# Weight statistics and ternary quantization moved from ScalarE and GpSimd to VectorE

## What was changed

In the sum pass, |w| is formed on VectorE as max(-w, w) with an accumulated sum, and 3 tiles are recorded behind each of the 32 layer-norm tiles in place of 47 in a block ahead of each half. In the quantization pass, VectorE compares w with the two thresholds (each result times 2) and adds the two and -2; the store waits for VectorE in place of GpSimd. GpSimd keeps the additions of the sums. The f32 staging tile of the layer norm gets two slots, each with its own wait for the matmuls that read it.

```diff
--- before.py
+++ after.py
@@ -224,17 +224,19 @@
             stg = wstg[:, slot * 1024:(slot + 1) * 1024]
             waits = []
             if idx >= 2:
-                waits.append(("sP0", p0b_abs[idx - 2]))
+                waits.append(("vV", p0b_abs[idx - 2]))
             ld = b.dma("scalar", f"qA{slot}", mk("dma_start", out=stg, in_=w3_tile(m, j)),
                        waits=waits)
             aw = [(f"qA{slot}", ld)]
             if idx >= 2:
                 aw.append(("gC", 2 * (idx - 2) + 2))
-            b.op("scalar", mk("activation", p0_scrap, stg[:, 0:512], Act.Abs,
+            b.op("vector", mk("scalar_tensor_tensor", p0_scrap, stg[:, 0:512], -1.0,
+                              stg[:, 0:512], Alu.mult, Alu.max,
                               accum_out=svec[:, 20 + slot:21 + slot]),
-                 inc="sP0", waits=aw)
-            ab = b.op("scalar", mk("activation", p0_scrap, stg[:, 512:1024], Act.Abs,
-                                   accum_out=svec[:, 22 + slot:23 + slot]), inc="sP0")
+                 inc="vV", waits=aw)
+            ab = b.op("vector", mk("scalar_tensor_tensor", p0_scrap, stg[:, 512:1024], -1.0,
+                                   stg[:, 512:1024], Alu.mult, Alu.max,
+                                   accum_out=svec[:, 22 + slot:23 + slot]), inc="vV")
             p0b_abs.append(ab)
             p0b_tiles_done[0] += 1
             n -= 1
@@ -246,7 +248,7 @@
             idx = p0b_emitted[0]
             m = idx // 32
             slot = idx % 2
-            aw0 = [("sP0", p0b_abs[idx])]
+            aw0 = [("vV", p0b_abs[idx])]
             if idx == 0:
                 aw0.append(("vV", e_init_v))
             b.op("gpsimd", mk("tensor_add", wacc[:, m:m + 1], wacc[:, m:m + 1],
@@ -289,26 +291,25 @@
             m, j = divmod(idx, 32)
             slot = idx % 2
             stg = wstg[:, slot * 1024:(slot + 1) * 1024]
-            lw = [("sP0", p0b_abs[95])]
+            lw = [("vV", p0b_abs[95])]
             if idx >= 2:
-                lw.append(("sP0", p0c_state["signB"][idx - 2]))
+                lw.append(("vV", p0c_state["signB"][idx - 2]))
             ld = b.dma("scalar", f"qA{slot}", mk("dma_start", out=stg, in_=w3_tile(m, j)), waits=lw)
             wA = [(f"qA{slot}", ld), ("vV", scale_ready[m])]
-            if idx >= 1:
-                wA.append(("gC", p0c_state["comb"][idx - 1]))
             qv = qout[slot] if m < 2 else qout[slot].bitcast(F16)
-            b.op("scalar", mk("sign", sgA[:, :], stg, bias=tcols[:, 6 + m:7 + m]),
-                 inc="sP0", waits=wA)
-            vB = b.op("scalar", mk("sign", sgB[:, :], stg, bias=tcols[:, 3 + m:4 + m]), inc="sP0")
+            b.op("vector", mk("tensor_scalar", sgA[:, :], stg, tcols[:, 3 + m:4 + m], 2.0,
+                              Alu.is_gt, Alu.mult), inc="vV", waits=wA)
+            vB = b.op("vector", mk("tensor_scalar", sgB[:, :], stg, tcols[:, 6 + m:7 + m], 2.0,
+                                   Alu.is_ge, Alu.mult), inc="vV")
             p0c_state["signB"][idx] = vB
-            wC = [("sP0", vB)]
+            wC = []
             if len(p0c_state["st"][slot]) >= 1:
                 wC.append((f"qAS{slot}", p0c_state["st"][slot][-1]))
-            vC = b.op("gpsimd", mk("tensor_add", qv, sgA[:, :], sgB[:, :]),
-                      inc="gC", waits=wC)
+            vC = b.op("vector", mk("scalar_tensor_tensor", qv, sgA[:, :], -2.0, sgB[:, :],
+                                   Alu.add, Alu.add), inc="vV", waits=wC)
             p0c_state["comb"][idx] = vC
             st = b.dma("scalar", f"qAS{slot}", mk("dma_start", out=s3_tile(m, j), in_=qv),
-                       waits=[("gC", vC)])
+                       waits=[("vV", vC)])
             p0c_state["st"][slot].append(st)
             p0c_state["i"] += 1
             n -= 1
@@ -319,6 +320,7 @@
     e_ln_store = {0: [], 1: []}
     e_norm_done = {}
     e_lnsum_mm = [None]
+    e_lnsum_slot = {0: None, 1: None}
     for g in range(2):
         mu_dst = mu1[:, 0:16] if g == 0 else mur2[:, 0:16]
         r_dst = r1c[:, 0:16] if g == 0 else mur2[:, 16:32]
@@ -344,7 +346,6 @@
         ev_ve = b.op("vector", mk("reciprocal", musq[:, 0:16], svec[:, 0:16]), inc="vV")
         es = b.op("scalar", mk("activation", r_dst, musq[:, 0:16], Act.Sqrt),
                   inc="sC", waits=[("vV", ev_ve)])
-        p0b_tiles_chunk(47)
         first = True
         for _ in range(2):
             b.op("vector", mk("scalar_tensor_tensor", sqs[:, 0:16], r_dst, 1.0,
@@ -360,12 +361,12 @@
             xt = AR2[:, i * 1024:(i + 1) * 1024].bitcast(F16)
             slot = i % 2
             lns = AR3[:, 8192 + slot * 1024:8192 + (slot + 1) * 1024].bitcast(F16)
-            lnf = xstage[:, 0:1024]
+            lnf = xstage[:, slot * 1024:(slot + 1) * 1024]
             waits = []
             if len(e_ln_store[slot]) >= 1:
                 waits.append((f"qGLN{slot}", e_ln_store[slot][-1]))
-            if e_lnsum_mm[0] is not None:
-                waits.append(("tM", e_lnsum_mm[0]))
+            if e_lnsum_slot[slot] is not None:
+                waits.append(("tM", e_lnsum_slot[slot]))
             ev_f = b.op("vector", mk("tensor_scalar", lnf, xt,
                                      mu_dst[:, i:i + 1], r_dst[:, i:i + 1],
                                      Alu.subtract, Alu.mult), inc="vV", waits=waits)
@@ -379,11 +380,13 @@
                                         skip_group_check=True),
                            inc="tM" if ds == 7 else None,
                            waits=[("vV", ev_f)] + (bw(5) if t_idx == 0 and ds == 0 else []))
+            e_lnsum_slot[slot] = em5
             e_lnsum_mm[0] = em5
             st = b.dma("gpsimd", f"qGLN{slot}",
                        mk("dma_start", out=s_ln1[t_idx * 128:(t_idx + 1) * 128, :], in_=lns),
                        waits=[("vV", ev)])
             e_ln_store[slot].append(st)
+            p0b_tiles_chunk(3)
             p0b_add_chunk(3)
     p0b_tiles_chunk(96)
     p0b_add_chunk(96)
@@ -817,7 +820,7 @@
             w0.append(("qGX1", e_p3_x1st))
         if tt == 0:
             w0 += [("vV", e_p3_v), ("gP", e_p3_g), ("tM", e_p2_tensor),
-                   ("sP0", p0c_state["signB"][95])]
+                   ("vV", p0c_state["signB"][95])]
         if tt >= 2:
             w0.append(("vV", e_q1[tt - 2]))
         ld = b.dma("sync", f"qX1{slot}", mk("dma_start", out=xi, in_=s_x1[tt * 128:(tt + 1) * 128, :]),
```

## The computation

```python
def _weight_quant(w):
    scale = 1.0 / jnp.clip(jnp.mean(jnp.abs(w)), 1e-05)
    wq = jnp.clip(jnp.round(w * scale), -1.0, 1.0) / scale
    return w + jax.lax.stop_gradient(wq - w)
def _bitlinear(x, w):
    return jnp.einsum('bsi,oi->bso', _act_quant(x), _weight_quant(w))
...
x = x + _L0_attn_ref(_layernorm(x), w_qkv, w_fc, b_fc, gamma, beta)   # softmax attention, projection, layer norm
h = _layernorm(x)
x = x + _bitlinear(silu(_bitlinear(h, w_gate)) * _bitlinear(h, w_up), w_down)   # 1024 -> 4096 -> 1024
```

## The kernel as it stood

| | before |
|---|---|
| time, median of 3 | 5669.54 us (5661.19 to 5671.68) |
| time of the profiled execution | 5667.65 us |
| its span, slowest core (core 1) | 5666.1 us |
| spans of the 8 cores | 5616.3 to 5666.1 us |
| busy: PE, DVE, ACT, POOL | 26%, 38%, 14%, 9% |
| DMA moved | 387.91 MB, mean 68 GB/s |
| chain that ended last: DVE, DMA, SP queue, PE, ACT, POOL | 31%, 21%, 16%, 9%, 8%, 5% |

### One profiled run, no edit

How to read it: one execution, slowest core, us unless ns; L and a number is a source line. 1 busy time by engine, 2 the same in 40 slices (tenths; PEclk the granted TensorE clock), 3 DMA queues, 4 the chain that set the end, 5 groups by cost and what they waited for, 6 DMA issues and landing times.

```text
span 5666.1 us, 29395 instructions; the slowest of 8 cores (5616.3 to 5666.1 us)
## 1 busy us (share of the span) xinstructions
PE 1465.4 (26%) x5824; PEld 654.7 (12%) x5824; DVE 2147.2 (38%) x3558; ACT 781.4 (14%) x1236; POOL 497.4 (9%) x568
## 2 busy tenths in 40 slices
PE   1212011730000444442017001700156002550035
PEld 1212000310000111110003000300022001220012
DVE  3031020300000444444762883288313882148800
ACT  1212102122222111111012000200002000120000
POOL 1111012212222111111000000000000000000000
PEclk9999995865555666665558555855588556875578
DMA  3434653353222000000134002400254003520045
GB/s 85 126 87 128 177 161 90 93 124 95 81 83 75 21 28 28 24 23 28 45 70 88 8 15 69 95 8 15 59 121 74 8 15 74 119 60 15 8 91 125
DMA packets 675567, 387.91 MB, mean 68 GB/s; under 512 B 610881, under 2 KB 610881, under 8 KB 673346
## 3 DMA queue, kind: packets, MB, share of 16 engines
q1 hardware_dynamic: 613122, 188.87, 16.1%
q10 hardware_dynamic: 41472, 125.85, 7.4%
q0 software_dynamic: 20800, 71.32, 3.8%
HBM read 163.59 MB, written 88.08 MB: 44 GB/s over the span
## 4 chain that ended last, share of the span: by engine, by line
DVE 31%; DMA 21%; SPq 16%; PE 9%; ACT 8%; issue 7%; POOL 5%; DVEq 1%; ACTq 1%; POOLq 0%
DVE AR L34 24%; SPq L34 16%; PE pb L34 9%; DMA wstg<-w_up 5%; DMA wstg<-w_down 4%; DMA AR<-s_wd 4%; DVE svec L34 4%; DMA wstg<-w_gate 4%; ACT p0scr L34 4%; POOL p0scr L34 3%; ACT AR L34 2%; POOL AR L34 1%; ACT p0f L34 1%; DMA s_wqkv<-AR 1%; DVEq L62 1%
## 5 line engine op out<-in xcount | busy, mean ns | idle before, releaser
L34 PE MATMUL pb<-AR 128*128 128x512 f16 (+1 forms) x4864 | 1242.3, 419 | 2752.9 <-DMA AR<-s_wd 1283.8
L34 PEld LDWEIGHTS pb<-AR 128*128 128x128 f16 (+1 forms) x4864 | 507.6, 106 | 3491.3 <-issue 3061.0
L34 DVE TENSOR_TENSOR AR<-AR 128x1024 f16<-128x1024 f16 (+2 forms) x528 | 339.9, 644 | 705.2 <-ACT AR L34 587.9
L34 DVE CAST AR<-pb 128x512 bf16<-128x512 f32 (+1 forms) x228 | 157.7, 692 | 898.1 <-PE pb L34 722.8
L34 DVE SCALAR_TENSOR_TENSOR AR<-AR 128x1024 f16<-128x1024 f16 (+2 forms) x384 | 470.5, 1225 | 42.8 <-DVE AR L34 3.7
L34 ACT ACTIVATE p0scr<-wstg,tcols 128x1024 bf16<-128x1024 f32 x192 | 220.3, 1147 | 986.7 <-DVE tcols L34 243.0
L34 DVE TENSOR_SCALAR AR<-AR 128x1024 f16<-128x1024 f16 x640 | 273.4, 427 | 69.0 <-DVE AR L34 1.4
L34 POOL TENSOR_TENSOR p0scr<-p0scr 128x1024 bf16<-128x1024 bf16 (+1 forms) x96 | 203.0, 2114 | 735.2 <-ACT p0scr L34 735.1
L34 PE MATMUL pb<-ones_cf,xstage 128*128 128x1 f32 x512 | 113.4, 351 | 478.0 <-DVE xstage L34 478.0
L34 ACT ACTIVATE AR<-AR,s2c 128x1024 f16<-128x1024 f16 x64 | 73.4, 1148 | 1177.8 <-DVE AR L34 855.8
L34 DVE SCALAR_TENSOR_TENSOR AR<-pb,a2d,AR 128x512 f32<-128x512 f32 x32 | 24.0, 751 | 554.4 <-PE pb L34 383.0
(11 more groups left out here) (115 smaller groups left out, 999.6 us busy)
## 6 DMA issues: line engine op xcount, KB each, us to landing
wstg<-w_gate ACTq DMA_DIRECT2D x64, 512.0 KB, 3.8
wstg<-w_up ACTq DMA_DIRECT2D x64, 512.0 KB, 3.8
wstg<-w_down ACTq DMA_DIRECT2D x64, 512.0 KB, 4.0
AR<-s_x SPq DMA_DIRECT2D x32, 512.0 KB, 4.0
s_xq<-AR POOLq DMA_DIRECT2D x16, 1024.0 KB, 4.2
xstage<-w_qkv SPq DMA_DIRECT2D x24, 512.0 KB, 4.9
AR<-x_full POOLq DMA_DIRECT2D x32, 256.0 KB, 14.1
s_ln<-AR POOLq DMA_DIRECT2D x32, 256.0 KB, 2.9
```

What stands on the lines that cost most here:

```text
L34: return getattr(E, meth)(*args, **kw)
```

## Timing with the edit

Change in run time: -3.6%.

The changed kernel takes 5459.01 us (median of 8 runs, 5453.16 to 5469.58) against 5660.48 us for the kernel before (median of 8 runs). The ratio is 0.9644, with a 95% interval of 0.9632 to 0.9655: about 201 us faster.

The account below looks back on a forecast made before the run. The prediction took one-at-a-time loads to bound the sum stage and a serial load-to-store tile the quantization stage; 145 us gained less 20 lost gave 5669 - 125 = 5545 us, range 5490 to 5620.

Parts of the forecast that it names:

- how the sum pass gains: Mean of |w| beside the layer norm: two loads under way instead of one, about 3.2 us a tile, loads 4.9 us apart before.
- its size: Sum pass, mean of |w|: 1.6 us less a tile over 94 tiles, about 145 us gained.
- what comes back in the quantization stage: Quantization beside projections: last two projection groups fall between tiles, 120 us back; fc matmul chain exposed, about 65 us.
- the term of a quantization tile: Ternary quantization: VectorE needs about 3.1 us for what takes 4.8 us; 1.7 us x 96 gives 165 us gained.
- this stage would lose about 20 us: Quantization stage net: 165 us gained on tiles against 120 us and about 65 us back, about 20 us lost.
- the serialization that was charged 185 us: Quantization stage: VectorE's program order puts projections between tiles and the fc chain behind them, 185 us exposed.

## Looking back

### Why the prediction was right in kind and wrong in size

**The main cause** of the 201 us is that in the sum pass the next weight load is no longer held behind the arithmetic on the tile before it, so that up to two loads are under way instead of one. Before, ScalarE's queue held both the arithmetic on a tile and the issue of the next load, in program order, so the next load was issued only when this tile had landed and the second half of its arithmetic had begun, although its slot was free before. When |w| left that queue, the queue only issued. Two runs show that it is the issue and not the engine: with nothing but the loads moved to SyncE's queue, and |w| left on ScalarE, the kernel took 5480.99 us, 183 us less than before; and with the change complete but one load at a time, it took 5652.26 us, 193 us more than the change. The change's sum pass alone took 5495.91 us (168 us less), its quantization pass alone 5644.43 us (19 us less).

What the runs do not separate is a load that runs beside the arithmetic from two loads that run beside each other. With one load at a time a load landed after 3.2 us, which is already about the 3.0 to 3.2 us that a tile takes in the changed kernel, where each load lands after 4.2 us.

The Trainium skill, in "DMA: Bandwidth & Descriptors", section "Issuing engines are not separate DMA queues", says that initiating DMAs on several engines saves only the time on the sequencer that it takes to initiate them. That time does not account for the gain here: 94 loads, whose issue takes 0.34 us each in the timeline (32 us in all), gave 183 us. What was saved is the wait of an issue behind arithmetic in an in-order queue.

**Right: how the sum pass gains.** The prediction said that one load was under way and that two would be, at about 3.2 us a tile instead of 4.9. The chain after has 3.2 us in the first half and, later, 125 us for 14 steps of three tiles, 3.0 us a tile.

**Too small: its size.** It put the gain at 145 us; the eight cores' mean is 164 us by the end of the stage, and 8 us more up to the first projection, in a stage that the prediction left unchanged. The 8 us were not traced further. Most of the 19 us between 145 and 164 us is a slip of arithmetic: from the prediction's own 4.9 and 3.2 us a tile, 94 tiles gain 160 us, and its 1.6 us a tile gives 150 us.

**Right: what comes back in the quantization stage.** The prediction said that VectorE's program order would set the projections between the blocks of tiles (120 us back) and the fc matmul chain behind them (65 us back). In the chain after, groups two to four take 33 + 64 + 62 = 159 us by themselves; before, only the second held up the tiles, by about 22 us (the stores of two tiles are issued at 1014.42 and 1045.82, where 9.5 us is usual). That is 137 us back, 11 us of it from the second group, which the prediction did not count. The tail from the last tile to attention grew from about 11 to 68 us, 57 us back. Both are shown by runs that take them away: with the tiles recorded between the evictions the kernel took 5345.51 us, 114 us less than the change; with the last tiles split around the column sums 5413.66 us, 45 us less.

**The step that failed** is the term of a quantization tile, which counted only the engine work that a tile saves, "1.7 us x 96 gives 165 us", and with it the sentence that this stage would lose about 20 us. It gained 25 us. By the slowest cores' chains the tiles took 944.4 us before (868.6 to 1835.0 us, less the 22 us of the second group) and 722.7 us after, in four blocks (115.6 + 202.2 + 204.0 + 200.9 us). That is 222 us, 2.3 us a tile. Of this the engine work is 4.84 - 3.02 = 1.82 us a tile, 175 us, a little more than forecast, as a comparison takes 0.86 us with its gap where 0.9 us was assumed.

The other 47 us come from the waits for the loads, which the prediction held constant. Estimated from the spacing of the stores in the two timelines, they are three gains and a loss, which come to 49 us together and so meet the 47 us only roughly:

- In stretches where little else runs, a load lands after 3.5 us where it took 3.8 us before, 0.3 us less a tile: about 30 us. Why was not explained.
- Before, 24 tiles beside projections and transposing loads took 10.6 us each where 9.4 us is usual, and their loads landed after 4.8 to 5.0 us: about 30 us, which are gone, because the order that exposes the projections also keeps them apart from the tiles.
- The first tile of the second, third and fourth block finds its load landed, as that ran beside the projections: three waits of 4.3 us, 13 us.
- Against this, transposing loads now run beside the head of the fourth block, where a load lands after 5.2 us, one of them after 11.46 us. There and at the heads of the other blocks the tiles lose about 24 us.

So the serialization that was charged 185 us gave about 19 us of it back, and I charged only the loss; 30 us more came from a quicker load whose cause stays open.

The range was too narrow: it allowed 55 us below the forecast, and the term of the tiles alone was 57 us too small, that of the sum pass another 19 us, against 17 us that the projections gave back beyond the forecast.

The VectorE price of a comparison is in keeping with the Trainium skill, "VectorE: DVE Perf Modes", section "The perf-mode tier table (the rule you actually need)", which gives tensor_scalar on f32 in SBUF a 2x mode. This trace has 753 ns for the comparison of 1024 f32 elements per partition. The addition with scalar_tensor_tensor, which that table does not list, took 1225 ns for 1024 bf16 elements.

### What to carry to other kernels

Before you move arithmetic to another engine because a chain alternates load and arithmetic, look at whose queue issues the loads: if it is the queue that does the arithmetic, issue from an idle queue first, which here gave 183 us by one word, where the whole change gave 201 us. When work moves onto an engine that also evicts matmuls, count what its program order newly puts in series, and price the transfers of each part again with what the new order sets beside it. Work that waits for loads hides short evictions if it is recorded between them: 114 us here, with the same instructions.

### What the runs showed of the hardware

A 512 KB load took a median of 3.2 us from issue to landing in the run that has one under way at a time, and 4.2 us in the changed kernel, which has two; the pitch of a tile was about 5.0 us in the one and 3.1 us in the other. In the kernel before, with one under way, it took 3.7 us. The same load beside projections and transposing loads took 4.8 to 5.2 us.
